# Graph kernel: logits by node, output stage after the second pair, scores as one f32 product

## What was changed

Scores: q and k are kept as f32, not split, and a score is one f32 product. ScalarE copies them with their bias; VectorE's subtraction of the rounded half is gone. The context has buffers of its own.

Logits: the features are made by node (four tiles of 128 nodes, as the gate is); tanh goes to the same layout. w_src and w_dst are multiplied elementwise (three tiles on GpSimd, one on VectorE) and summed by VectorE. The extremes of the destination logits are found by a reduction, two transposes and another reduction; a product with a diagonal spreads the maximum back. The exponentials of the destination are taken by node, so their turning is gone.

Order: the output stage of the previous graph comes after the second pair of heads; the first key product, two value products, layer-norm statistics of the graph after next, and stores and loads are moved too.

```diff
-                terms = ((qk_hi, qk_hi), (qk_lo, qk_hi), (qk_hi, qk_lo))
-                for n, (l, r) in enumerate(terms):
-                    for i in range(2):
-                        rows = slice(i * DH0, (i + 1) * DH0)
-                        ins = nc.tensor.matmul(bank_of(g, "s", p, t, i)[:], l[rows, 0, p, q], r[rows, 1, p],
-                                               start=(n == 0), stop=(n == len(terms) - 1))
...
+                for i in range(2):
+                    rows = slice(i * DH0, (i + 1) * DH0)
+                    mark_full(nc.tensor.matmul(bank_of(g, "s", p, t, i)[:], qk[rows, 0, p, q], qk[rows, 1, p],
+                                               start=True, stop=True), g, "s", p, t, i)
```

TensorE, second layer:

```diff
-                for c in range(FC):
-                    by_feature(b, "feat", "w1", 1, c)
-                for c in range(FC):
-                    logits(b, c)
-                for c in range(FC):
-                    drained(pe, b, "feat", c)
-                for t in range(TT):
-                    turn_feat(b, t)
+                for t in range(TT):
+                    by_node(b, "feat", hT_hi[1], hT_lo[1], "w1", t)
                 gate_product(b, 0)
                 gate_product(b, 1)
-
-                pe.wait_ge(rows_ready, 2 * b + 1)
-                bank_free(pe, b, "uq", 0)
-                settle(pe)
-                for c in range(TT):
-                    ins = nc.tensor.transpose(bank_of(b, "uq", 0)[:, c * ROWS:(c + 1) * ROWS],
-                                              uq_rows[:, c * P:(c + 1) * P], ident_f[0:ROWS, 0:ROWS])
-                mark_full(ins, b, "uq", 0)
+                if more:
+                    values(b + 1, 0)
+                turn_dots(b)
                 gate_product(b, 2)
+                spread_top(b)
+                gate_product(b, 3)
                 pe.wait_ge(rlo_ready, b + 1)
                 for j in SPREADS:
                     spread(b, j)
-                gate_product(b, 3)
-                if more:
-                    values(b + 1, 0)
+                if more:
+                    values(b + 1, 1)
...
+            def turn_dots(b):
...
+                for k in range(2):
+                    ins = nc.tensor.transpose(bank_of(b, "top", 0)[0:NH1, k * P:(k + 1) * P], tops[:, k], ident_f[:])
+                ins.then_inc(tops_turned, 1)
+                for t in range(TT):
+                    ins = nc.tensor.transpose(acc[1][0:NH1, t * P:(t + 1) * P], dots[:, t, 0:NH1], ident_f[:])
+                ins.then_inc(src_turned, 1)
```

VectorE, second layer:

```diff
+                token_sum(b, 0)
+                token_sum(b, 1)
+                dot_sum(b, 0)
+                token_sum(b, 2)
+                dot_sum(b, 1)
+                token_sum(b, 3)
+                last_product(b)
+                dot_sum(b, 2)
+                dot_sum(b, 3)
+
+                dve.wait_ge(dots_ready, (b + 1) * TT)
+                dst = dots[:, :, NH1:NDOT].rearrange("p t h -> p h t")
+                nc.vector.tensor_reduce(tops[:, 0], dst, AX_X, ALU.max)
+                nc.vector.tensor_reduce(tops[:, 1], dst, AX_X, ALU.min).then_inc(tops_ready, 1)
+                gate_sum(b, 0)
...
+            def dot_sum(b, t):
...
+                nc.vector.tensor_reduce(dots[:, t], prod[t].rearrange("p k (a e) -> p (k a) e", a=NH1),
+                                        AX_X, ALU.add).then_inc(dots_ready, 1)
```

GpSimd:

```diff
+            def dot_product(b, t):
...
+                nc.gpsimd.tensor_tensor(prod[t], th[:, t].unsqueeze(1).to_broadcast([P, 2, D]), wsd_f[:],
+                                        ALU.mult).then_inc(prod_ready, 1)
...
                 for t in range(TT):
                     normalise(g, 1, t)
-                if fin:
-                    copy_adj(g)
-                if fin:
-                    add_out(g - 1, 0)
                 for t in range(TT):
                     normalise(g, 2, t)
                 if fin:
-                    for t in range(1, TT):
+                    for t in range(TT):
                         add_out(g - 1, t)
+                    copy_adj(g)
```

More of the change, by code:

```diff
@@ L31 @@
 ROWS = DROW + NH1
+NDOT = 2 * NH1
 NSM = 4
@@ L138, in build @@
         pick = sb("pick", [P, NH1], F32R)
-        bias_c = sb("bias_c", [P, 3 * NPAIR + 1])
+        bias_c = sb("bias_c", [P, 3 * NPAIR])
         bias_f, bias_h = (sb(n, [P, D]) for n in ("bias_f", "bias_h"))
-        wsd_f = sb("wsd_f", [P, FC, ROWS])
+        bias_1 = sb("bias_1", [P, DH1])
+        wsd_f = sb("wsd_f", [P, 2, D])
+        ones_c = sb("ones_c", [P, 1])
         x_in = sb("x_in", [P, TT, D])
@@ L159, in build @@
         mhalf = sb("mhalf", [P, TT])
[L162 to L165, removed]
+        qk = sb("qk", [P, 2, NPAIR, N])
+        ctx_lo = sb("ctx_lo", [P, NPAIR, N], F32R)
+        ctx_hi = sb("ctx_hi", [P, NPAIR, N], F32R)
         sm = sb("sm", [P, NSM, N])
@@ L204, in build @@
         fin_f = view(20, TT, D)
-        dd_rows = view(26, N)[0:ROWS]
         x_rows = view(28, N)[0:NH1]
         r_full = view(30, N)[0:NH1]
-        rows_s = view(32, N)[0:ROWS]
-        rows_b = view(34, N)[0:ROWS]
+        dots = view(34, TT, NDOT)
+        tops = view(34.375, 2, NH1)
+        dd = view(34.5, TT, NH1)
+        diag = view(34.75, NH1)[0:NH1]
         t_ring = view(38, 2, N)
@@ L212, in build @@
         r_near = view(26, HG, N)
-        feat = view(42, FC, N)
+        prod = [view(42 + 3 * t, 2, D) for t in range(TT)]
         edge = view(42, 8, N)
@@ L265, in build @@
         th_ready = sem("th_ready")
-        logits_b_full = sem("logits_b_full")
-        logits_b_ready = sem("logits_b_ready")
-        logits_full = sem("logits_full")
+        prod_ready = sem("prod_ready")
+        last_prod_ready = sem("last_prod_ready")
+        dots_ready = sem("dots_ready")
+        tops_ready = sem("tops_ready")
+        tops_turned = sem("tops_turned")
+        src_turned = sem("src_turned")
+        diag_ready = sem("diag_ready")
+        uq_ready = sem("uq_ready")
+        nq_ready = sem("nq_ready")
         logits_used = sem("logits_used")
@@ L417, in turn @@
                 spread_rows(b)
+                store(b)
+                if x_too:
+                    next_x(b + 2)
                 turn_adj(b + 1)
@@ L533, in layer2 @@
                     nc.gpsimd.tensor_tensor(xres[:, t], xres[:, t], hn[:, t], ALU.add).then_inc(resid_ready, 1)
+                for t in range(TT - 1):
+                    dot_product(b, t)
                 if more2:
                     root(b + 2, 0)
-                filled(pool, b, "norm2", TT - 1)
-                pool.wait_ge(resid_ready, (b + 1) * TT)
-                settle(pool)
-                for t in range(TT):
-                    nc.gpsimd.tensor_scalar(hn[:, t], hn[:, t], 1.0, 1.0, ALU.add, ALU.mult).then_inc(h2p_ready, 1)
-                if more2:
-                    norm1(b + 2)
+                times_u(b, 0)
                 for n in range(STEPS):
-                    if n < TT:
-                        times_u(b, n)
+                    if n < TT - 1:
+                        times_u(b, n + 1)
                     last_edge(b, n)
@@ L553, in layer2 @@
                     add_bias(b + 1)
+                filled(pool, b, "norm2", TT - 1)
+                pool.wait_ge(resid_ready, (b + 1) * TT)
+                settle(pool)
+                for t in range(TT):
+                    nc.gpsimd.tensor_scalar(hn[:, t], hn[:, t], 1.0, 1.0, ALU.add, ALU.mult).then_inc(h2p_ready, 1)
+                if more:
                     for t in range(TT):
                         normalise(b + 1, 0, t)
+                if more2:
+                    norm1(b + 2)
             root(0, 0)
@@ new lines, in layer2 @@
+                    qk_copy(b + 1, 1, "q")
+                for t in range(TT):
+                    filled(act, b, "feat", t)
+                    dst = th[:, t] if t < TT - 1 else acc[0][:, 0:D]
+                    nc.scalar.activation(dst, bank_of(b, "feat", t)[:, 0:D], ACT.Tanh).then_inc(th_ready, 1)
+                if more:
+                    value(b + 1, 0)
+                act.wait_ge(logits_used, b + 1)
+                nc.scalar.activation(r_rows[0:NH1], x_rows, ACT.Exp, scale=1.0 - LEAKY)
@@ L754, in layer2 @@
+                nc.scalar.activation(r_full, x_rows, ACT.Exp, scale=1.0 - LEAKY).then_inc(rows_ready, 1)
+                drained(act, b, "top", 0)
+                nc.scalar.activation(uqT[:, :, 0:NH1], dd, ACT.Exp)
+                nc.scalar.activation(uqT[:, :, NH1:NDOT], dd, ACT.Exp, scale=LEAKY - 1.0).then_inc(uq_ready, 1)
+                act.wait_ge(uq_ready, b + 1)
+                nc.scalar.activation(nqT[:], uqT[:, :, NH1:NDOT], ACT.Copy, scale=-1.0).then_inc(nq_ready, 1)
                 tanh_gate(b, 0)
-                drained(act, b, "uq", 0)
@@ L761, in layer2 @@
                     if more and n == 1:
-                        value(b + 1, 0)
+                        value(b + 1, 1)
                     if n in TANH_AT:
@@ L765, in layer2 @@
```

(158 more changed lines are left out.)

128 lines of the change are left out of this document (40 added, 88 removed).

## What the kernel has to compute

```python
h = relu(layernorm(x))
q, k, v = heads(h @ Wq + bq), heads(h @ Wk + bk), heads(h @ Wv + bv)
probs = softmax(q @ k.T / 8 + where(adj, 0, -9e15))
x = x + (probs @ v) @ Wf + bf

f = relu(layernorm(x))
h = f @ W                                   # 12 heads of 32
th = tanh(h)
attn = leaky(th @ w_src + (th @ w_dst).T, 0.2)
attn = softmax(where(adj, attn, -999))
o = elu(attn @ h + b)
gate = sigmoid(f @ H_w.T + H_b)
x = x + gate * o + (1 - gate) * f
```

## The kernel as it stood

| | |
|---|---|
| time, median of 3 runs | 1714.07 us (1713.73 to 1714.3) |
| profiled execution, its own time | 1714.12 us |
| its span in the profile | 1712.0 us |
| granted TensorE clock, mean | 0.991 |
| busy, VectorE | 1319.2 us (77%) |
| busy, ScalarE | 1108.8 us (65%) |
| busy, GpSimd | 1085.3 us (63%) |

### One profiled run, no edit

The page is one execution under the profiler, slowest core; times in us unless marked ns, Lnnn a source line. Parts: engine busy times, 40 slices in busy tenths (PEclk is TensorE's granted clock), DMA queues, the critical chain, the costliest instruction groups (busy, mean ns, idle before and its releaser), DMA issues.

```text
span 1712.0 us, 34026 instructions
## 1 busy us (share of the span) xinstructions
PE 1619.6 (95%) x12144; PEld 988.6 (58%) x12144; DVE 1319.2 (77%) x3129; ACT 1108.8 (65%) x2231; POOL 1085.3 (63%) x1351
## 2 busy tenths in 40 slices
PE   6799999999999999999999999999999999999985
PEld 4474655657565574655756566574655746566461
DVE  4778787786878868788787878868788786877847
ACT  2757576675767757576675767757577575767745
POOL 4547676675756756676575756756667576765736
PEclk9899999999999999999999999999999999999988
DMA  5010212101122120211202111120211202112001
GB/s 175 20 69 2 75 51 57 69 14 63 51 58 68 25 101 1 75 51 47 79 8 68 51 56 69 25 74 29 74 51 34 92 2 74 51 38 69 18 26 57
DMA packets 77925, 90.41 MB, mean 53 GB/s; under 512 B 38080, under 2 KB 73536, under 8 KB 73664
## 3 DMA queue, kind: packets, MB, share of 16 engines
q1 hardware_dynamic: 77760, 88.24, 16.1%
HBM read 66.99 MB, written 12.85 MB: 47 GB/s over the span
## 4 chain that ended last, share of the span: by engine, by line
PE 68%; DVE 19%; issue 5%; ACT 5%; POOL 2%; DMA 0%; DVEq 0%; POOLq 0%
PE work L1163 16%; PE score L1163 14%; PE acc L1305 8%; PE acc L1252 6%; PE acc L1299 6%; DVE sm L871 4%; PE score L1219 4%; PE work L1235 3%; PE work L1299 3%; ACT arena L620 3%; DVE stats L824 2%; DVE xres L897 2%; DVE arena L881 2%; DVE hT_lo L846 2%; PE acc L1266 2%
## 5 line engine op out<-in xcount | busy, mean ns | idle before, releaser
L462 POOL TENSOR_SCALAR arena<-arena,rinv 128x512 f32<-128x512 f32 x384 | 285.6, 759 | 167.5 <-DVE rinv L877 167.5
L620 ACT ACTIVATE arena<-sm,nmax 128x512 f32<-128x512 f32 x384 | 273.2, 714 | 89.9 <-DVE nmax L871 89.9
L871 DVE CUSTOM_DVE_ANT_0 sm<-score,mask 128x512 f32<-128x512 f32 x384 | 247.3, 685 | 58.3 <-PE score L1219 57.3
L499 POOL TENSOR_TENSOR arena<-arena,adjT 128x512 f32<-128x512 f32 x192 | 224.0, 1167 | 101.3 <-ACT arena L656 97.0
L469 POOL TENSOR_TENSOR rstd<-var,mhalf 128x1 f32<-128x1 f32 x128 | 68.7, 549 | 241.9 <-DVE var L833 241.9
L1252 PE MATMUL acc<-arena,v_tok 128*64 128x512 f32 x768 | 194.5, 613 | 14.6 <-DVE arena L881 13.8
L1305 PE MATMUL acc<-arena,u_den 128*3 128x512 f32 x1536 | 200.3, 592 | 0.0
L1235 PEld LDWEIGHTS work<-ident_f,arena 64*128 64x128 f32 x2560 | 99.4, 139 | 107.0 <-DVE arena L881 63.8
L656 ACT ACTIVATE arena<-arena,uqT 128x512 f32<-128x512 f32 x192 | 138.9, 723 | 6.3
L924 DVE SCALAR_TENSOR_TENSOR arena<-arena,uqT,score 128x512 f32<-128x512 f32 x192 | 130.3, 742 | 14.5 <-PE acc L1305 14.5
L1299 PE MATMUL acc<-arena 128*32 128x512 f32 x1024 | 134.9, 598 | 1.0 <-DVE arena L924 0.7
(11 more groups left out here) (177 smaller groups left out, 4211.5 us busy)
## 6 DMA issues: line engine op xcount, KB each, us to landing
arena<-r_scratch SPq DMA_DIRECT2D x16, 1024.0 KB, 4.7
sm<-r_scratch SPq DMA_DIRECT2D x16, 1024.0 KB, 6.8
x_in<-in_x SPq DMA_DIRECT2D x16, 768.0 KB, 4.6
xb<-in_x SPq DMA_DIRECT2D x16, 768.0 KB, 4.5
out_x<-xres SPq DMA_DIRECT2D x64, 192.0 KB, 1.9
adj_u<-in_adj SPq DMA_DIRECT2D x16, 256.0 KB, 3.2
adjT<-adj_b SPq DMA_TRANSPOSE x64, 2.5
arena<-in_wk SPq DMA_DIRECT2D x1, 576.0 KB, 6.1
```

The costliest lines, as they stand in the source:

```text
L462: nc.gpsimd.tensor_scalar(pr, pr, rinv[:, p, t, i:i + 1], 1.0, ALU.mult, ALU.mult).then_inc(probs_ready, 1)
L499: nc.gpsimd.tensor_tensor(edge_at(n, HG - 1), t_ring[:, n % 2], adjT[:, n % TT], ALU.mult).then_inc(last_edge_ready, 1)
L620: nc.scalar.activation(probs[p % 2 * 2 + i][:, t], sm[:, n % NSM], ACT.Exp, scale=-1.0, bias=nmax[:, p, t, i:i + 1], accum_out=rsum[:, p, ...
L871: mark_drained(nc.vector.tensor_tensor_reduce(sm[:, n % NSM], bank_of(g, "s", p, t, i)[:], mask[:, t], 1.0, 3.0e38, ALU.add, ALU.min, nmax ...
```

## A guess before measuring

TensorE, busy 95% of the span, was taken as the bound. Per graph 3.67 us removed, less 0.9 and 1.7 us added, left about 1.1 us, 17 us in all: 1697 us, range 1672 to 1722 us.

## On the chip

New time over old: 0.9917, so faster.

| | before | after |
|---|---|---|
| time, median | 1713.9 us (1712.13 to 1714.3) | 1699.34 us (1698.79 to 1699.38) |
| ratio, 95% interval | | 0.9917 (0.9901 to 0.9933) |
| span of the profiled execution | 1712.0 us | 1697.6 us |
| granted TensorE clock, mean | 0.991 | 0.989 |

The kernel is 14.6 us faster. The first part of the page after answers to the earlier trace rows.

What follows compares the result with a forecast made beforehand.

Steps and rivals of the forecast that it cites:

- The prediction's own terms for the three: TensorE work per graph: logits remove 3.67 us and add 0.9 us, the order's effects cancel, scores add 1.7 us.
- TensorE bounds the kernel: Whole kernel: TensorE is busy 95% of the span, so its work change per graph, times 16, moves the time.
- the condition on other engines' chains: Whole kernel: TensorE's work sets the time only as long as no other engine's chain becomes the longer one.
- I expect the edges to start about when they did.: VectorE's path from features to edges: token sums, dot products and maxima are added, yet the edges' start stays about unchanged.
- a longer chain, by 2 us: Rival, path to the edges: 2 us longer per graph, giving about 1730 us; no chance of its own, slower overall 0.21.
- a little shorter: Edge stage, twelve steps of about 25 us: a little shorter without the subtraction and with one value product moved ahead.
- The scores, 12 x 0.14 us per graph: Attention scores on TensorE: one f32 product takes 1.01 us against 0.87 us for three terms, 1.7 us more per graph.
- a relief that the prediction named and gave no price: VectorE loses six subtractions of rounded halves; no size in us was given.
- Moving the output stage ... I let cancel.: Output stage: moving it hides small waits but puts GpSimd work close to the next use; taken to cancel.
- The way to the other side: Rival, scores: f32 halves do not overlap, 0.86 us more per tile, 165 us, near 1865 us; slower overall 0.21.

## Afterwards

### Why the prediction was close: three misses that cancelled

The changed kernel took 1699.34 us, 14.6 us less than before; 1697 us were forecast, within 1672 to 1722 us. The main cause of the measured outcome is that three parts, put one on top of the other, moved the time by -8.8 us (logits by node, with the moves outside the attention: 1704.45 us, against 1713.21 us for the kernel before, run beside it), -13.5 us (the new order in attention added: 1690.9 us) and +8.4 us (the f32 scores added: 1699.34 us). The prediction's own terms for the three, 16 graphs each, were -44, 0 and +27 us. None of the three was near; that their sum was is luck.

- **"TensorE bounds the kernel", so its work times 16 is the time, as long as no other engine's chain becomes the longer one.** TensorE's work fell from 1619.6 to 1601.7 us busy, by 17.9 us, against 17 us forecast. That too is a sum of misses: the logits took 35.8 us off it, the new order 5.1 us, and the f32 scores added 23.0 us. The step from work to time failed. With the logits alone the 35.8 us of work were worth 8.8 us of time (1619.6 to 1583.8 us busy). The f32 scores, put alone into the kernel before, added 23.3 us of work and 9.0 us of time. A busy share of 95% was an average over stages, in some of which TensorE waited for VectorE (13.8 us at one context product of each graph), and the condition on other engines' chains did not hold.
- **"I expect the edges to start about when they did."** This step failed first, and it is where much of the logits' gain went. Of one graph, the edges start 17.06 us after the features where it was 15.78 us, and TensorE waits 1.15 us for them, 20.0 us over the sixteen graphs, although it has one more value product to fill the time. What TensorE no longer does was work beside VectorE's chain from features to edges, and that chain became longer. The prediction had a longer chain, by 2 us, as a rival; it came with 1.28 us. About 1.0 us of it are three small copies that VectorE makes while GpSimd multiplies: 0.70, 0.17 and 0.81 us, where each took 0.17 us before. With the copies made as reductions, the same values in the same place, they took 0.16 us each, the edges started 16.04 us after the features, and the kernel took 1690.57 us, 8.8 us less. Only 0.46 us of the 1.02 us reached TensorE in that graph, because the first edge on GpSimd then ended last, 0.10 us before the first aggregation.
- **The edge stage "a little shorter".** That was so: 24.53 us from the first edge to the end of the last on VectorE, where it was 26.20 us. The named reason, VectorE's subtraction that sat among the edges, is 0.74 us of it. Another was not named: VectorE no longer waits for TensorE to free an edge buffer (0.4 us in the whole span for the middle twelve edges of each graph, 14.5 us before, 0.9 us a graph). The term had no price. (Three edges take 2.03 us, a quarter of 8.13 us, and not 2.06 us; nothing in the sum hangs on it.)
- **The scores, 12 x 0.14 us per graph.** The size of a tile was right (1.01 us against 0.87 us). The cost was not: 8.4 to 9.0 us in place of 27 us. TensorE's idle time fell by 14.6 us where the f32 scores came on top of the rest, and by 14.8 us where they came alone. VectorE's six subtractions per graph are gone at the same time, a relief that the prediction named and gave no price. But it is not shown that they are the reason: TensorE's waits for GpSimd's divisions and for VectorE's maxima shrank too (10.0 to 8.0 us and 7.0 to 5.2 us in the kernel before), as they would when longer products stand in front of them.
- **"Moving the output stage ... I let cancel."** The new order in attention was worth 8.7 us with f32 scores and 13.5 us with the scores in three terms. With f32 scores most of it is one move that the prediction left out of its sum: the first key product of the next graph goes ahead of the last context product of the second pair, where TensorE waited 0.92 us per graph for VectorE's copy of the turned attention weights (13.8 us in all). With that product alone put back the kernel took 1706.63 us, 7.3 us more.
- **The way to the other side**, the two halves of a score not overlapping as f32 (about 1865 us), did not come: both halves together take 1.01 us, where a second half on its own was priced at 0.86 us more. The Trainium skill, "TensorE: Matmul & The Clock Gate", section "Part 3: Packing small matmuls — row/col tiling", says that matmuls on different rows of the array run at the same time; the 1.01 us agree.

Open: the parts do not add exactly. With the new order and the f32 scores both undone the kernel took 1704.45 us, where undoing one at a time (+8.7 and -8.4 us) sums to 1699.6 us. Of these 4.9 us, TensorE's waits at the transposes are about 4 us by amount (4.7 us with both undone, 0.9 and 0.5 us with one); that they are the cause was not tried. It also stays open what hides the cost of the f32 scores.

### What to carry to other kernels

A bound engine at 95% over the span may be at the mercy of another in the very stage that a change acts on: ask there which engine's chain ends last, and price work removed and work added against that chain, not against the busy share. Work taken from the bound engine is worth something only as far as what it was hiding becomes shorter too; here 35.8 us of it bought 8.8 us. When one chain is shortened, look which ends next: here VectorE's chain became 1.02 us shorter and GpSimd's edge let TensorE have 0.46 us. Before a wait is accepted, look for a ready product of the next item that can stand in front of it: moving one such product was worth 7.3 us and added no work.

### What the runs showed of the hardware

VectorE copies 128x16 f32 from SBUF to SBUF three times per graph while GpSimd makes two products. The first copy took 0.70 us and ended at 936.96 us, 0.03 us after GpSimd's first product (935.87 us + 1.06 us = 936.93 us); the third took 0.81 us and ended at 937.76 us, 0.03 us after the second product (936.89 us + 0.84 us = 937.73 us). The second copy, which starts just before GpSimd's second product does, took 0.17 us. The same copy out of PSUM took 0.17 us beside idle GpSimd, and a reduction that writes the same values took 0.16 us beside the same GpSimd product. So it is the copy's kind together with GpSimd's work that costs, not its size. The Trainium skill, "SBUF — State Buffer", section "Who interferes with whom", says that a VectorE copy within SBUF can enter a mode that takes the port pair shared with GpSimd, so that the one that comes second waits for the whole instruction of the other, and that a reduction never does. The trace agrees: the two slow copies end with GpSimd's products, and the reductions took 0.16 us beside them.

A f32 product of a pair of heads costs 1.01 us for 512 columns and three f32r terms 0.87 us, so the single f32 product saves no TensorE time here; what it saves is VectorE's split of its operands: VectorE was busy 1359.2 us with it and 1426.3 us with the three terms.
